# Sparse mixture of experts: the stores of each step's products go from the sync queue to ScalarE's own queue

## The chip, the cores and the metric

One core of one Trainium2 chip. The metric is the device time of one execution in microseconds (us); lower is better. A core has five engines with an instruction stream each: TensorE (PE; its weight loads are listed as PEld), VectorE (DVE), ScalarE (ACT), GpSimd (POOL) and the sync engine (SP), which here only issues DMAs. The streams meet through semaphores.

## The reference, cut to what matters

Four residual layers act on x of 8 x 256 tokens with 128 features: a relative-position attention, a sparse mixture of 8 experts (top 2), a cross attention, and a mixture of 16 experts with a shared one. The change is in the second layer:

```python
def _L0_ffn_ref(x, Wr, W1, W2, W3):          # x is layernormed
    gate_logits = xf @ Wr
    w, idx = jax.lax.top_k(gate_logits, TOP_K)           # TOP_K = 2, NUM_EXPERTS = 8
    w = jax.nn.softmax(w, axis=-1)
    comb = jnp.sum(w[:, :, None] * jax.nn.one_hot(idx, NUM_EXPERTS, dtype=w.dtype), axis=1)
    h = jnp.einsum('nc,ech->neh', xf, W1)                # HIDDEN = 192
    g = jnp.einsum('nc,ech->neh', xf, W3)
    y = jnp.einsum('neh,ehc->nec', jax.nn.silu(h) * g, W2)
    out = jnp.einsum('nec,ne->nc', y, comb)
```

## The kernel before

The layers follow one another, and each engine runs one program per layer; a layer's programs are generators, and the layer before calls `next(ahead[...])` at chosen points to run pieces of the next one early. Two such joints matter here. The first steps of the sparse mixture run inside the last batches of the first attention (up to about 248 us in the profile), and pieces of the second attention run inside the mixture's steps (`ahead_at`: sync at steps 8 and 23, ScalarE and TensorE from step 17 on). Between two layers stands the end of a block, at which all engines meet.

**The sparse mixture** (`routed_experts`) sorts tokens by expert. The 2048 tokens come in two halves (`PARTS = 2`). For each half the router's logits and a ranking give every token two slots; GpSimd scatters the token's normalized row into a table `slots` in HBM with 16 indirect DMAs (`scatter`, each counting up the semaphore `scattered`). A half's table is 23 tiles of 128 slots, and each tile belongs to one expert, whose offset TensorE reads into registers (`load_owners`, line 1302). The tiles are worked in steps of two (`STEPS`): 12 steps a half, the last of each half with one tile, 24 in all, and `SECOND = 12`. One step s is

- `load(s)` on the sync queue: `slots` to `xt`, four buffers (`LOADS = 4`), released by TensorE's `turn(s - 4)`; the first load of a half waits for all scatters of that half;
- `turn(s)` on TensorE (line 1294) into one PSUM bank, `input_turned(s)` on ScalarE (line 1191);
- `up(s)` on TensorE (line 1312), `tanhs(s)` on ScalarE (line 1198), `hidden(s)` on VectorE (lines 1120 and 1124);
- `turn_hidden(s)` on TensorE (line 1322), `hidden_turned(s)` on ScalarE (line 1205);
- `down(s)` on TensorE (line 1334) into one PSUM bank `y`, and `out(s)` on ScalarE (line 1211), which copies it to `ys`, two buffers;
- `store(s)` on the sync queue (line 954): `ys[s % 2]` to the table `slots_out` in HBM, counting up `y_out[s % 2]`, for which `out(s + 2)` waits.

The parts of a step are staggered: when TensorE works on `up(s)`, it turns the hidden rows of step s - 1 and runs `down(s - 2)`; ScalarE runs in the same order, with `out(s - 2)` at the end of its round. TensorE's order in one round is `up(s)`, `turn(s + 2)`, `turn_hidden(s - 1)`, `down(s - 2)`, and then a piece of the next layer where there is one. At the joint of the two halves (s = 12) the first half is drained first: `turn_hidden(11)`, `down(10)`, `down(11)`, `load_owners(1)`, and only then `turn(12)`, `turn(13)`. The sync queue has its own order there: `store(10)`, `load(12)`, `load(13)`, `store(11)`, `load(14)`, `load(15)`. At s = 8 the sync queue also issues the ten loads of the second attention's weights, behind `store(6)`; at s = 23 it issues the four key-mask DMAs of that attention (line 1495), between `store(21)` and `store(22)`.

GpSimd gathers each token's two product rows from `slots_out` (line 906), the first gather of a half behind all stores of that half, and VectorE adds them to X (`combine`, at steps 15, 17, 19 and 21 for the first half, the rest in the attention). For step 3 and 4 ScalarE also copies the router's logits and ranks of the second half, from which the indices of its scatters come.

Of the kernel before, what the change touches and what calls it, by code (L numbers as in the profile page):

```python
# [30 lines left out]
def after(eng, sem, count):  # L31

    if not (isinstance(count, int) and count <= 0):
        eng.wait_ge(sem, count)
# [734 lines left out]
def routed_experts(nc, ctx, X, ident, bank, d, ahead, ahead_at):  # L769
# [5 lines left out]
    TILES = (2 * P * PART + (P - 1) * E) // P  # L775
    STEPS = [(h, j, min(2, TILES - j)) for h in range(PARTS) for j in range(0, TILES, 2)]
    N = len(STEPS)
    first = [sum(n for _, _, n in STEPS[:s]) for s in range(N + 1)]
    PAD = 6
    LOADS = 4  # L780
    ROW = 2 * HID

    def sb(name, shape, dt=F32, during=ctx):
        return during.enter_context(nc.sbuf_tensor("m0_s_" + name, shape, dt))

    def sem(name):
        return ctx.enter_context(nc.semaphore("m0_" + name))

    slots = nc.dram_tensor("m0_slots", [PARTS * TILES * P, D], F32).ap()
    slots_out = nc.dram_tensor("m0_slots_out", [PARTS * TILES * P, D], F32).ap()  # L790
# [41 lines left out]
    ys = sb("ys", [P, 2, 2, D])  # L832
# [28 lines left out]
    hT_full, hidT_ready, y_full, ys_ready = sem("hT_full"), sem("hidT_ready"), sem("y_full"), sem("ys_ready")  # L861
    y_out = [sem("y_out0"), sem("y_out1")]
# [4 lines left out]
    def turn_fill(k):  # L867
        return 2 * k + k // 2

    def logits_fill(k):  # L870
        return 2 * k + 1 + k // 2

    def rank_fill(h):
        return 5 * h + 4
# [12 lines left out]
    def rows_of(table, tile, n):  # L887

        return table[P * tile:P * (tile + n), :].rearrange("(n p) d -> p n d", p=P)
# [36 lines left out]
    def sync_program(sp):  # L926
        def clear(h, tile):
            n = min(CLEARED, TILES - tile)
            sp.dma_start(rows_of(slots, TILES * h + tile, n), zeros[:].unsqueeze(1).to_broadcast([P, n, D])
                         ).then_inc(cleared[h], 16)  # L930

        sp.dma_start(Wr[:], d["m0_Wr"]).then_inc(router_in, 16)
        sp.dma_start(rows[:], d["m0_before"]).then_inc(router_in, 16)
        sp.dma_start(tables[:], d["m0_tables"].unsqueeze(0).to_broadcast([P, E * E + E + TILES])).then_inc(router_in, 16)
        yield
        sp.wait_ge(zeros_set, 1)
        for tile in range(0, TILES, CLEARED):
            clear(0, tile)
            yield
        sp.dma_start(W[:], d["m0_Wgu"]).then_inc(w_in, 16)  # L940
        for tile in range(0, TILES, CLEARED):
            clear(1, tile)

        def load(s):
            h, j, n = STEPS[s]
            if j == 0:
                sp.wait_ge(scattered, 16 * 2 * PART * (h + 1))
            after(sp, turned_full, s - LOADS + 1)
            sp.dma_start(xt[:, s % LOADS, 0:n, :], rows_of(slots, TILES * h + j, n)).then_inc(x_in[s % LOADS], 16)

        def store(s):
            h, j, n = STEPS[s]
            sp.wait_ge(ys_ready, s + 1)
            sp.dma_start(rows_of(slots_out, TILES * h + j, n), ys[:, s % 2, 0:n, :]).then_inc(y_out[s % 2], 16)

        for s in range(LOADS):
            load(s)
        yield
        sp.dma_start(Wd[:].rearrange("k (e f) -> k e f", f=ROW)[:, :, 0:2 * D], d["m0_Wd"]).then_inc(wd_in, 16)
        for s in range(N):  # L960
            if s == SECOND:
                store(s - 2)
                load(s)
                load(s + 1)
                store(s - 1)
                load(s + 2)
                load(s + 3)
            elif 2 <= s != SECOND + 1:
                store(s - 2)
            if s + LOADS < N and not SECOND - LOADS <= s < SECOND:  # L970
                load(s + LOADS)
            if s in ahead_at["sync"]:
                next(ahead["sync"])
        for s in range(N - 2, N):
            store(s)

    SECOND = N // PARTS

# [183 lines left out]
    def scalar_program(act):  # L1162
        def normalize(k):
            act.wait_ge(rstd_ready, 2 * k + 2)
            for t in range(T):
                ins = nc.scalar.activation(xn[:, T * k + t, :], X[:, (T * k + t) * D:(T * k + t + 1) * D], ACT.Identity,
                                           bias=shift[:, t:t + 1], scale=rstd[:, t:t + 1])
            ins.then_inc(xn_ready, 1)

        def turned_input(k):  # L1170
            act.wait_ge(route_full, turn_fill(k) + 1)
            nc.scalar.copy(xnT[:], route[:]).then_inc(route_read, 1)

        def logits(k):
            act.wait_ge(route_full, logits_fill(k) + 1)
            act.wait_ge(pads, 2)
            nc.scalar.copy(lg[:, :, 0:E], route[:, 0:T * E].rearrange("p (t e) -> p t e", e=E)).then_inc(route_read, 1)

        def gate(k):
            act.wait_ge(gate_in, k + 1)  # L1180
            nc.scalar.activation(th[:], diff[:], ACT.Tanh, scale=0.5).then_inc(gate_out, 1)

        def ranks(h):
            act.wait_ge(route_full, rank_fill(h) + 1)
            nc.scalar.copy(rank[:], route[:, 0:(PART + 1) * E].rearrange("p (t e) -> p t e", e=E)).then_inc(route_read, 1)

        def input_turned(s):
            n = STEPS[s][2]
            act.wait_ge(turned_full, s + 1)
            after(act, up_full, first[max(s - 2, 0)])  # L1190
            nc.scalar.copy(xT[:, s % 3, 0:n * P], turned[:, 0:n * P]).then_inc(xT_ready, 1)

        def tanhs(s):
            for i in range(STEPS[s][2]):
                n = first[s] + i
                act.wait_ge(up_full, n + 1)
                after(act, hid_ready, n - 3)
                nc.scalar.activation(tanh[:, n % 4, :], products[n % 3][:, 0:HID], ACT.Tanh, scale=0.5
                                     ).then_inc(tanh_ready, 1)

        def hidden_turned(s):
            n = STEPS[s][2]
            act.wait_ge(hT_full, s + 1)
            after(act, y_full, s - 1)
            nc.scalar.copy(hidT[:, s % 2, 0:2 * n * P], hT[0:HALF, 0:2 * n * P]).then_inc(hidT_ready, 1)

        def out(s):
            n = STEPS[s][2]
            act.wait_ge(y_full, s + 1)
            after(act, y_out[s % 2], 16 * (s // 2))  # L1210
            nc.scalar.copy(ys[:, s % 2, 0:n, :], y[:, 0:n * P].rearrange("p (n d) -> p n d", d=D)).then_inc(ys_ready, 1)

        for k in range(3):
            normalize(k)
            yield
            turned_input(k)
            yield
            logits(k)
            yield
            gate(k)  # L1220
            yield
            if k == 1:
                ranks(0)
                yield
        input_turned(0)
        input_turned(1)
        yield
        for s in range(N):
            if s == SECOND:
                hidden_turned(s - 1)  # L1230
                out(s - 2)
                out(s - 1)
                input_turned(s)
                input_turned(s + 1)
            if s == 3:
                logits(3)
            if s == 4:
                ranks(1)
            tanhs(s)
            if s == 2:  # L1240
                turned_input(3)
            if s == 4:
                gate(3)
            if s + 2 < N and not SECOND - 2 <= s < SECOND:
                input_turned(s + 2)
            if s >= 1 and s != SECOND:
                hidden_turned(s - 1)
            if s >= 2 and not SECOND <= s < SECOND + 2:
                out(s - 2)
            if s == 1:  # L1250
                normalize(3)
            if s in ahead_at["scalar"]:
                next(ahead["scalar"])
        hidden_turned(N - 1)
        next(ahead["scalar"])
        out(N - 2)
        out(N - 1)

    def tensor_program(pe):
# [94 lines left out]
        for s in range(N):  # L1354
# [21 lines left out]
            if s in ahead_at["tensor"]:  # L1376
# [6 lines left out]
        next(ahead["tensor"])  # L1383

    programs = dict(sync=sync_program(nc.sync), gpsimd=gpsimd_program(nc.gpsimd), vector=vector_program(nc.vector),
                    scalar=scalar_program(nc.scalar), tensor=tensor_program(nc.tensor),
                    gather=gather, combine=combine, x_new=x_new, route_read=route_read)

# [1371 lines left out]
```

## Time and profile before

| | |
|---|---|
| median of 3 runs | 624.98 us (624.72 to 629.5) |
| the profiled execution | 626.05 us, of which the span of its instructions is 624.2 us |
| TensorE busy | 543.6 us (87%) |
| VectorE busy | 422.7 us (68%) |
| ScalarE busy | 386.6 us (62%) |
| GpSimd busy | 262.5 us (42%) |
| mean granted TensorE clock | 0.953 of full speed |
| the sparse mixture's 24 steps | about 244 to 338 us of the span |

A busy share is a mean over the whole span; the steps of the mixture lie in a stretch of some 94 us. Times in the rows are counted from the span's start. A row's bracket gives how long the engine had been idle before it and what ended the idling.

### The profile page before, as it was taken

Reading aid. Unit: us, or ns where it says so; the run is one execution under the profiler, and the core shown is the slowest. Engines: PE = TensorE matmul, PEld = TensorE weight load, DVE = VectorE, ACT = ScalarE, POOL = GpSimd, SP = SyncE. Lnnn points to the kernel's source line nnn. Section 1 sums busy time; section 2 is a strip of 40 time slices with the busy share of each in tenths; the row PEclk is TensorE's granted clock in tenths of the full one; section 3 lists DMA queues with packets and bytes.
Section 4 is the critical chain, followed back from the end, with each engine's and each line's share of the span. In section 5 each row is a group of like instructions: output and inputs, shape, how many; then the busy total and the mean of one; then the engine's idle time right before and its main releaser. Section 6 shows DMA issues by size and latency. Waiting matters only on the chain. (4 is left out here: it accounts for less than half of the span.)

```text
span 624.2 us, 11815 instructions
## 1 busy us (share of the span) xinstructions
PE 543.6 (87%) x3456; PEld 378.2 (61%) x3456; DVE 422.7 (68%) x1474; ACT 386.6 (62%) x828; POOL 262.5 (42%) x249
## 2 busy tenths in 40 slices
PE   3778798888888877895997999999999887999997
PEld 2446566565565555674785666666666555676764
DVE  3286667658666775670664788888888774878863
ACT  3567677767765544662675687778678753455443
POOL 5255554645642881374543603130121402554543
PEclk9699999899988888996999899999999998999999
DMA  9899999797984992445333302210410101000000
GB/s 274 236 341 297 293 308 320 233 323 227 285 253 155 297 335 88 102 145 144 92 91 81 77 2 56 47 43 19 127 35 1 35 1 39 1 18 0 19 18 17
DMA packets 106990, 85.46 MB, mean 137 GB/s; under 512 B 7440, under 2 KB 102672, under 8 KB 106800
## 3 DMA queue, kind: packets, MB, share of 16 engines
q1 hardware_dynamic: 103728, 79.91, 43.6%
q0 software_dynamic: 2192, 4.72, 2.5%
q8 instruction: 30, 0.49, 0.3%
q14 instruction: 32, 0.26, 0.1%
q10 hardware_dynamic: 1008, 0.08, 0.1%
HBM read 39.86 MB, written 36.44 MB: 122 GB/s over the span
## 5 line engine op out<-in xcount | busy, mean ns | idle before, releaser
L273 POOL TENSOR_TENSOR a_Tm<-a_T,a_rowmax 128x512 f32<-128x512 f32 (+1 forms) x58 | 85.1, 1469 | 94.2 <-DVE a_rowmax L348 91.7
L1612 DVE TENSOR_REDUCE a_nmax<-bank 128x2 f32<-128x512 f32 x128 | 87.3, 696 | 21.2 <-PE bank L1837 14.0
L1734 ACT ACTIVATE a_PT<-bank 128x512 f32<-128x512 f32 x128 | 73.9, 608 | 37.3 <-PE bank L1854 37.2
L348 DVE CUSTOM_DVE_ANT_0 a_T<-bank,a_tr 128x128 f32<-128x128 f32 (+1 forms) x256 | 75.2, 353 | 22.5 <-PE bank L645 22.2
L495 ACT COPY a_qe<-bank 128x512 f32<-128x512 f32 x96 | 54.5, 594 | 32.2 <-PE bank L634 29.8
L2518 PE MATMUL bank<-m_s_xparts,m_s_parts 128*128 128x512 f32 x216 | 67.7, 449 | 1.0 <-PEq L2003 0.9
L503 ACT ACTIVATE a_PT<-bank 128x512 f32<-128x512 f32 x96 | 54.5, 606 | 16.2 <-PE bank L654 15.5
L1854 PE MATMUL bank<-a_qm,a_kmask 128*128 128x256 f32 x256 | 62.9, 328 | 1.7 <-DVE a_qm L1621 0.8
L2200 POOL TENSOR_TENSOR m_s_hid<-m_s_scaled,m_s_bcS 128x512 f32<-128x512 f32 x32 | 41.2, 1292 | 49.9 <-DVE m_s_scaled L2338 43.1
L654 PE MATMUL bank<-identity,a_Tm 128*128 128x128 f32 x384 | 55.4, 282 | 7.6 <-ACT a_PT L503 4.2
L1854 PEld LDWEIGHTS bank<-a_qm,a_kmask 128*128 128x128 f32 x256 | 42.3, 191 | 27.0 <-issue 17.6
L1837 PE MATMUL bank<-a_kmask,a_qst 128*128 128x512 f32 x128 | 55.2, 432 | 2.8 <-DVE a_nmax L1612 1.7
L654 PEld LDWEIGHTS bank<-identity,a_Tm 128*128 128x128 f32 x384 | 46.4, 145 | 17.9 <-issue 8.2
L2518 PEld LDWEIGHTS bank<-m_s_xparts,m_s_parts 128*128 128x128 f32 x216 | 41.0, 194 | 19.3 <-issue 12.3
L634 PE MATMUL bank<-a_ErM,a_qst 128*128 128x512 f32 x96 | 43.7, 485 | 9.1 <-DVE a_kst L331 4.2
L645 PE MATMUL bank<-a_kmask,a_qst 128*128 128x512 f32 x96 | 40.7, 479 | 11.7 <-DVE a_rowmax L348 11.5
L1871 PE MATMUL bank<-a_PT,a_vaug 128*32 128x256 f32 x512 | 40.3, 390 | 1.6 <-ACT a_PT L1734 1.6
L2417 ACT ACTIVATE m_s_tanh<-bank 128x512 f32<-128x512 f32 x36 | 21.5, 598 | 31.6 <-PE bank L2518 30.8
L1008 POOL DMA_INDIRECT m_slots<-m_s_xn,m_s_index x32 | 32.3, 1009 | 18.8 <-DVE m_s_index L1097 9.9
L331 DVE SCALAR_TENSOR_TENSOR a_qst<-bank,a_bqR,a_high 128x256 fp32r<-128x256 f32 x32 | 14.0, 479 | 36.8 <-ACT a_high L470 36.8
L906 POOL DMA_INDIRECT m_s_xn<-m_slots_out,m_s_index x32 | 31.4, 980 | 16.6 <-issue 8.7
L1312 PE MATMUL bank<-m_s_W,m_s_xT 128*128 x92 | 37.5, 528 | 0.8 <-DVE m_s_hid L1124 0.8
(215 smaller groups left out, 1139.1 us busy)
## 6 DMA issues: line engine op xcount, KB each, us to landing
relative_scores<-a_qe SPq DMA_DIRECT2D x32, 512.0 KB
a_tr<-relative_scores SPq DMA_DIRECT2D x32, 512.0 KB, 6.0
relative_scores<-a_qe SPq DMA_DIRECT2D x32, 256.0 KB, 4.7
a_tr<-relative_scores SPq DMA_DIRECT2D x32, 256.0 KB, 4.1
a_kmask<-a_kst SPq DMA_DIRECT2D x64, 128.0 KB, 4.0
m_s_xt<-m_slots SPq DMA_DIRECT2D x22, 128.0 KB, 2.8
m_slots_out<-m_s_ys SPq DMA_DIRECT2D x22, 128.0 KB, 1.9
m_slots<-m_s_zeros SPq DMA_DIRECT2D x6, 384.0 KB, 5.2
```

Of the source, the lines that this page charges most:

```text
L273: nc.gpsimd.tensor_tensor(Tm[:, g % 2, :, c], T[:, g % 2, :, c], rowmax[:, g % 2, t, :].unsqueeze(2).to_broadcast([P, HH, P * (t + 1)]), A ...
L348: ins = nc.vector.tensor_tensor_reduce(out=T[:, g % 2, hh, c], in0=src[:, k * n:k * n + n], in1=tr[:, g, hh, c], scale=1.0, scalar=LOWEST, ...
L495: nc.scalar.copy(to, src).then_inc(ring_read, 1)
L503: nc.scalar.activation(to, ttb[(g + f) % 2][:].rearrange("p (h i) -> p h i", i=P), ACT.Exp, scale=SCALE).then_inc(pt_ready, 1)
L634: nc.tensor.matmul(to[:], qst[:, p, g, t * P:t * P + P], er, start=True, stop=True).then_inc(ring_full, 1)
L654: ins = nc.tensor.transpose(ttb[(g + f) % 2][:, hh * P:hh * P + P], Tm[:, g % 2, hh, f * P:f * P + P], ident[:])
L1612: nc.vector.tensor_reduce(nmax[:, g % 2, f // 2, c:c + QUAD + 1:QUAD], score_bank(u, f)[:].rearrange("p (h j) -> p h j", j=S), AX.X, ALU.m ...
L1734: nc.scalar.activation(PT[:, g % 2, f].rearrange("p j i -> p (j i)"), stb[f % 2][:], ACT.Exp, scale=SCALE).then_inc(pt_ready, 1)
L1837: nc.tensor.matmul(score_bank(G * b + g, f)[:], qst[:, p, g, t * P:t * P + P], kmask[p][:, 2 * k:2 * k + 2, g, :], start=True, stop=True). ...
L1854: ins = nc.tensor.matmul(stb[f % 2][:, jt * S:jt * S + S], kmask[p][:, f, g, jt * P:jt * P + P], qm[:, g % 2, :], start=True, stop=True)
L2200: nc.gpsimd.tensor_tensor(hid[:, n % (LAG + 1), :], scaled[:, m % 2, :], bcS[:, m % 2, :], ALU.mult).then_inc(hid_weighed, 1)
L2518: ins = nc.tensor.matmul(to, parts[:, which, wp, i, :], x[:, xp, :], start=(n == 0), stop=(n == 2))
```

## The change

The 24 stores leave the sync program. ScalarE issues each one itself, right behind its copy `out(s)`, after a wait for that copy. What is left on the sync queue are the loads, the ten weight loads at s = 8 and the key-mask DMAs at s = 23; at the joint of the halves it issues `load(12)` to `load(15)` in a row.

```diff
-        def store(s):
-            h, j, n = STEPS[s]
-            sp.wait_ge(ys_ready, s + 1)
-            sp.dma_start(rows_of(slots_out, TILES * h + j, n), ys[:, s % 2, 0:n, :]).then_inc(y_out[s % 2], 16)
-
         for s in range(LOADS):
             load(s)
         yield
         sp.dma_start(Wd[:].rearrange("k (e f) -> k e f", f=ROW)[:, :, 0:2 * D], d["m0_Wd"]).then_inc(wd_in, 16)
         for s in range(N):
             if s == SECOND:
-                store(s - 2)
-                load(s)
-                load(s + 1)
-                store(s - 1)
-                load(s + 2)
-                load(s + 3)
-            elif 2 <= s != SECOND + 1:
-                store(s - 2)
+                for i in range(s, s + LOADS):
+                    load(i)
             if s + LOADS < N and not SECOND - LOADS <= s < SECOND:
                 load(s + LOADS)
             if s in ahead_at["sync"]:
                 next(ahead["sync"])
-        for s in range(N - 2, N):
-            store(s)
...
             act.wait_ge(y_full, s + 1)
             after(act, y_out[s % 2], 16 * (s // 2))
             nc.scalar.copy(ys[:, s % 2, 0:n, :], y[:, 0:n * P].rearrange("p (n d) -> p n d", d=D)).then_inc(ys_ready, 1)
+            h, j, _ = STEPS[s]
+            act.wait_ge(ys_ready, s + 1)
+            act.dma_start(rows_of(slots_out, TILES * h + j, n), ys[:, s % 2, 0:n, :]).then_inc(y_out[s % 2], 16)
```

## Rows read from the trace of the kernel before

**Rows 1.** Busy time by stretch; columns: stretch, its length, engines, clock, DMA.

```profile
core 0: us, PE busy (x) PEld busy (x) DVE busy (x) ACT busy (x) POOL busy (x), PEclk, DMA share, GB/s
260.00:280.00 20.00, 20.00 (x129) 15.78 (x128) 14.16 (x53) 12.62 (x36) 11.22 (x12) 1.00 0.40 118
280.00:300.00 20.00, 12.98 (x56) 9.25 (x55) 3.45 (x10) 5.58 (x16) 10.08 (x11) 0.66 0.49 139
...
298.00:299.00 1.00, 1.00 (x4) 0.75 (x3) 0.43 (x3) 0.67 (x2) 0.86 (x1) 0.50 0.24 66
```

**Rows 2.** Timeline of the sync queue; columns: start, duration, instruction, count, idle.

```profile
277.23 0.47 SPq L1479 DMA_DIRECT2D a_WqR<-in_WqR_dram  x1
...
282.83 0.94 SPq L954 DMA_DIRECT2D m_slots_out<-m_s_ys  x2
...
286.68 0.36 SPq L954 DMA_DIRECT2D m_slots_out<-m_s_ys  x1
...
289.85 0.40 SPq L949 DMA_DIRECT2D m_s_xt<-m_slots  x1
...
290.29 2.29 SPq L949 DMA_DIRECT2D m_s_xt<-m_slots  x1
```

**Rows 3.** Timeline of ScalarE at the end of the first half.

```profile
282.87 0.58 ACT L1205 COPY m_s_hidT<-bank 96x512 f32<-96x512 f32 x1
286.28 0.37 ACT L1211 COPY m_s_ys<-bank 128x256 f32<-128x256 f32 x1 [2.83 <-DMA m_slots_out<-m_s_ys]
```

**Rows 4.** Timeline of TensorE in the same stretch.

```profile
282.67 1.06 PE L1334 MATMUL bank<-m_s_Wd,m_s_hidT 96*128 x8
...
286.89 2.05 PE L1334 MATMUL bank<-m_s_Wd,m_s_hidT 96*128 x8 [2.87 <-ACT m_s_ys L1211]
...
293.73 0.69 PE L1294 MATMUL bank<-identity,m_s_xt 128*128 128x128 f32 x2 [2.96 <-DMA m_s_xt<-m_slots]
```

**Rows 5.** Timelines of GpSimd and the sync queue: last scatters, first loads.

```profile
236.69 0.96 POOL L1008 DMA_INDIRECT m_slots<-m_s_xn,m_s_index  x1 [0.30 <-issue]
...
238.92 1.91 SPq L949 DMA_DIRECT2D m_s_xt<-m_slots  x4
...
284.59 0.96 POOL L1008 DMA_INDIRECT m_slots<-m_s_xn,m_s_index  x1 [0.30 <-issue]
```

**Rows 6.** Line 1302; then line 949's landings at 289.85, and at 238.9 to 240.4.

```profile
L1302 PEldq TENSOR_LOAD <-m_s_owner x2: 2280/2329/2378, 241.0 to 289.9; - x2
...
DMA to landing us min/median/max: 3.8/3.8/3.8
...
DMA to landing us min/median/max: 2.1/2.2/2.2
```

**Rows 7.** Timeline at the kernel's start, both queues.

```profile
1.68 0.45 ACTq L448 DMA_DIRECT2D a_bqR<-in_bqR_dram  x1
1.75 0.44 SPq L164 DMA_DIRECT2D a_WkR<-in_WkR_dram  x1
```

**Rows 8.** Timeline of ScalarE: steps 4, 8 and 19 with its idle times.

```profile
261.88 0.22 ACT L1185 COPY m_s_rank<-bank 128x72 f32<-128x72 f32 x1 [0.53 <-PE bank L1284]
...
274.24 0.33 ACT L1198 ACTIVATE m_s_tanh<-bank 128x192 f32<-128x192 f32 x1 [0.27 <-PE bank L1312]
...
276.43 0.37 ACT L1211 COPY m_s_ys<-bank 128x256 f32<-128x256 f32 x1 [0.31 <-PE bank L1334]
...
320.12 0.47 ACT L1716 ACTIVATE a_full<-bank,a_bqR 128x256 f32<-128x256 f32 x1 [0.49 <-PE bank L1821]
```

**Rows 9.** Timelines of ScalarE, TensorE, the sync queue and GpSimd at the mixture's end.

```profile
332.46 0.37 ACT L1211 COPY m_s_ys<-bank 128x256 f32<-128x256 f32 x1 [0.31 <-PE bank L1334]
332.73 0.38 ACT L1707 COPY a_xnT<-bank 128x256 f32<-128x256 f32 x1
...
333.25 1.10 PE L1821 MATMUL bank<-a_xnT,a_WqR 128*128 128x256 f32 x4 [0.39 <-ACT a_xnT L1707]
333.31 2.45 SPq L1495 DMA_DIRECT2D a_kmask<-a_kst  x4
...
338.21 0.53 POOL L1544 MEMSET a_nmax<- 128x512 f32 x1 [18.07 <-POOLq L1391]
```

## Prediction

> **What bounds the kernel now.** I number the 24 steps of the sparse mixture 0 to 23; steps 0 to 11 are the first half of the tokens, 12 to 23 the second, and I write load(s), store(s), up(s), down(s), ys(s) for a step's parts. Three readings set the argument.
>
> First, the busy table by stretch [rows 1]. From 260 to 280 us TensorE is busy 20.00 of 20.00 us at full clock: these steps end when TensorE ends, whatever the queues do. From 280 to 300 us it is busy 12.98 us at a clock of 0.66. The hole between the halves is where a change of queues can matter.
>
> Second, who is late in that hole. The sync queue started the ten weight loads of the next stage at 277.23 and got to store(7) only at 282.83 [rows 2]. The buffer of ys is two deep, so ScalarE's copy ys(9) waited 2.83 us for that store to land and began at 286.28, though ScalarE was free at 283.45 [rows 3] and down(9) ended at 282.67 + 1.06 = 283.73 [rows 4]. down(10) followed at 286.89 [rows 4], and down(11) behind it. On the sync queue store(10) stands ahead of load(12), so load(12) was issued at 289.85 [rows 2], and TensorE took it up at 293.73 after 2.96 us of idling for it [rows 4].
>
> Third, what load(12) needs: all 16 scatters of the second half, the last issued by GpSimd at 284.59. In the first half the same pair of events is 236.69 (last scatter) and 238.92 (load(0)), 2.23 us apart [rows 5]. So the data were there at 284.59 + 2.23 = 286.82, and load(12) stood 3.0 us behind stores that have nothing to do with it.
>
> **The change, part by part.**
>
> *Removed:* 24 stores and their waits from the sync queue. The loads of the first half now run ahead of ScalarE by the four-deep buffer, and the weight loads go out earlier, as soon as load(11) is out; both are used later, so nothing is gained there. Steps 2 to 11 are TensorE's own time [rows 1]: zero. What is gained lies in the hole. ys(9) can start at about 283.8. With its own store behind it (below), down(10) begins near 284.4 (a copy of 0.37 us, and 0.24 us from its end to the matmul, as at 286.28 to 286.89), takes 1.1 at full clock, and down(11) begins near 286.1. TensorE's register load of the tile owners then takes 2.33 us [rows 6] and is over near 288.8. So load(12), not the drain of the first half, becomes last: it is issued at 286.82 plus what the scatters themselves are late (0.1, below), 286.9.
>
> *From issue to TensorE:* 293.73 - 289.85 = 3.88 us before, landing 3.8 us [rows 6]. In the first half it landed in 2.2 us [rows 6]. The slow one overlaps the register load (289.9 to 292.3), with load(13)'s issue stretched to 2.29 us at the same moment [rows 2]. In the new order the register load (286.4 to 288.8) again lies over load(12), so I take 3.88: turn(12) at 290.8, a gain of 2.9 us. Bounds: 2.2 us of landing gives 289.2, a gain of 4.5; a scatter that lands 1.5 us later than in the first half gives 1.4. Every later step hangs on turn(12) (the second half's gathers wait for store(11), which is earlier too), so it moves the end one for one.
>
> *Added:* on ScalarE, 24 times, a wait for its own copy and a DMA issue. A store's issue on SP starts 0.03 us behind the copy (286.28 + 0.37 to 286.68) and takes 0.36 us [rows 2, 3]; the only issues of this ScalarE queue in the trace, at the kernel's start, take 0.45 us while SP issues as well in 0.44 us [rows 7]. I take 0.36 to 0.45, so 0.43 to 0.52 us of ScalarE's time per step with the gaps. Where it falls:
> - Steps 2 to 11 and 14 to 16: ScalarE idles 0.27 us after ys, and twice 0.31 us more in the step [rows 8]. The first tanh of the next step is some 0.2 us late, the second not at all; TensorE needs neither at once. Zero.
> - The chain to the scatters: store(0) stands ahead of the router's logits and store(1) ahead of the ranks, behind which ScalarE idled 0.53 us [rows 8]. 0.1 us, bounds 0 and 0.3. This goes one for one onto load(12), and is in the 286.9.
> - Steps 17 to 21, where the attention's projections share ScalarE: one idle of 0.49 us a step, right behind ys [rows 8]. The issue fits; 5 times 0 to 0.05: zero.
> - Step 23: behind ys(21) comes the copy of the attention's turned input at 332.73, 0.27 us after the start of ys(21), and TensorE waited for it (0.39 us, 333.25) [rows 9]. Now it comes after the copy's 0.37, 0.03 and 0.36 to 0.45 us: 333.25 to 333.3, so 0.5 us late. The projection, the copies behind it, ys(22), down(23) and ys(23) follow in one chain to the block's end, which GpSimd leaves at 338.21 [rows 9]. Cost 0.5 us. It is 0.4 at least; if this issue has to stand behind one of the four key-mask issues that SP makes at about the same time (2.45 / 4 = 0.61 us each [rows 9]), it is 1.1.
> - store(22) lies beside down(23); store(23) ends the block in place of SP's, at the same distance: zero.
>
> The profile's rows on issuing from two queues at once are these: ScalarE 0.45 us and SP 0.44 us, side by side, neither stretched [rows 7]. By the Trainium skill (Perfetto Trace Analysis, "DMA Instruction — HWDGE") the two sequencers share one descriptor generator and an issue includes a wait for its lock. By that rule the store of step 21 would wait for the key-mask issue beside it, and the tail would come out at the far end of its bound.
>
> *The attention's key-mask DMAs* leave SP about 2 us earlier relative to the stage, but TensorE's first scores start behind the block's end at 338.2, so nothing comes of it. After the block's end nothing changes; it shifts as a whole.
>
> Sum: -2.9 + 0.5 = -2.4 us. The profiled execution took 626.05 us (span 624.2), 1.07 over the median 624.98; so 623.65 against its own time and 622.6 against the median.
>
> **Rivals.**
>
> *The gain is given back (no effect).* The hole may be held by something the rows hide, such as the scatter's landing: load(12) came right behind store(10)'s issue, which shows that the data were there by 289.85, not since when. Then turn(12) stays near 293.7 and the tail's 0.5 us remains: 625.5. Against it: the 2.23 us of the first half, and no other wait in the hole. By the Trainium skill (DMA: Bandwidth & Descriptors, Issuing engines are not separate DMA queues) a second issuing engine saves the sequencer's issue time alone; by that rule this rival would hold. The rows speak against it here, since the time comes from load(12) no longer standing behind a store that waits, not from the issue's 0.36 us. Chance 0.16.
>
> *A livelier restart.* TensorE's granted clock was 0.50 (1.2 of 2.4 GHz) still at 298 to 299 [rows 1], five us after turn(12), though it ran nearly without a pause. If the shorter idling before turn(12) keeps the clock up, or load(12) lands in 2.2 us, about 2 us more is saved (at most half of those five us): 619 to 621. Against it: TensorE would still idle some four us ahead of turn(12), as it did before, when it went into the second half at 1.2 GHz. Chance 0.12.
>
> *Slower: ScalarE becomes the bound.* The mechanism is the price c of one issue on ScalarE. In steps 17 to 21 there is room for 0.49 - 0.04 = 0.45 us; beyond it each of five steps grows by c - 0.45, and the tail costs c + 0.04. Against the 2.9 us gained this decides from 5(c - 0.45) + c + 0.04 = 2.9, c = 0.85 us. At c = 1.2 us: 3.75 + 1.24, and 0.39 in each of the three plain steps of the second half (room 0.89 - 0.07), 6.2 in all, less 2.9: +3.3 us, 628.3. At load(13)'s 2.29 us it would be over +14. For it: issues of 2.29 us exist on SP. Against it: the other issues in these rows take 0.36 to 0.61, ScalarE's own 0.45. Chance 0.12, 627 to 631 and beyond.
>
> **How the numbers follow.** The forecast, 0.60, with its bounds -1 to -4 us: 621 to 624. The range of 8 in 10 takes in the first two rivals and leaves out the slower one and the edge of the fast one: 619.0 to 626.5. About 1% (6.2 us) is what a measurement of this kernel tells from no change; faster than that is only an edge of the second rival, 0.03, slower only the far part of the third, 0.03, and 0.94 lies between.
>
> **What the profile after would show.** ys(9) begins near 283.8 with no wait for a store; load(12) is issued near 286.9 and turn(12) starts near 290.8; ScalarE's issues last 0.36 to 0.45 us; the steps from 260 to 280 and 300 to 320 keep their length; the copy at 332.73 comes 0.5 us later relative to turn(12), and the block ends at 335.8 in place of 338.2. It is wrong if load(12) still waits for the scatters beyond 288, if ScalarE's issues exceed 0.85 us, or if TensorE waits in the steps where it did not.

## Result: 622.99 us, a ratio of 0.9935, and the profile after

The changed kernel takes 622.99 us (median of nine runs, 621.36 to 624.30) against 626.93 us for nine runs of the kernel before; the ratio is 0.9935, with a 95% interval of 0.991 to 0.996. That is 0.65% faster, clear of noise, inside the forecast's range of 619.0 to 626.5 us and inside the 1% to which it gave a chance of 0.94. The 3.9 us between the two medians are more than the 2.4 us forecast, and the interval's lower end is 2.5 us. Against the median shown ahead of the prediction it is 2.0 us less. The profiled execution took 624.18 us, span 622.4, where before it was 626.05 and 624.2: 1.8 us less.

The first thing to read is where the mixture begins, since the code ahead of it is the same. ScalarE's first tanh of step 0 starts at 248.70 before and 249.45 after, so the profiled execution of the changed kernel came into the mixture 0.75 us late. Counted from there it gained 1.8 + 0.75 = 2.55 us. All distances below are taken inside the mixture for that reason.

ScalarE in the changed kernel at the end of the first half (start, duration, and in brackets the idle time before and its cause):

```profile
284.56 0.37 ACT L1198 COPY m_s_ys<-bank 128x256 f32<-128x256 f32 x1 [0.31 <-PE bank L1324]
284.96 0.37 ACTq L1201 DMA_DIRECT2D m_slots_out<-m_s_ys  x1
...
287.66 0.27 ACT L1198 COPY m_s_ys<-bank 128x128 f32<-128x128 f32 x1 [0.95 <-PE bank L1324]
287.95 0.34 ACTq L1201 DMA_DIRECT2D m_slots_out<-m_s_ys  x1
```

TensorE, GpSimd and the sync queue in the same stretch:

```profile
285.17 1.13 PE L1324 MATMUL bank<-m_s_Wd,m_s_hidT 96*128 x8
...
286.94 0.68 PE L1324 MATMUL bank<-m_s_Wd,m_s_hidT 96*128 x4 [0.64 <-ACT m_s_ys L1198]
...
291.15 0.69 PE L1284 MATMUL bank<-identity,m_s_xt 128*128 128x128 f32 x2 [3.53 <-DMA m_s_xt<-m_slots]
...
285.35 0.96 POOL L995 DMA_INDIRECT m_slots<-m_s_xn,m_s_index  x1 [0.30 <-issue]
...
290.30 0.99 POOL L906 DMA_INDIRECT m_s_xn<-m_slots_out,m_s_index  x1 [1.91 <-DMA m_slots_out<-m_s_ys]
...
288.92 3.32 SPq L949 DMA_DIRECT2D m_s_xt<-m_slots  x5
```

The reader is to see three things. ys(9), at 284.56, waits 0.31 us for TensorE, where it waited 2.83 us for a store [rows 3]. down(10) and down(11) are over by 287.62, so the first half is drained early. And TensorE still idles 3.53 us ahead of turn(12), since load(12) was issued only at 288.92, 3.57 us after the start of the last scatter; the first half's pair was 2.23 us apart [rows 5].

The register load of the owners and the landing of load(12) in the changed kernel:

```profile
L1292 PEldq TENSOR_LOAD <-m_s_owner x2: 2279/2324/2369, 241.8 to 287.1; - x2
...
DMA to landing us min/median/max: 2.2/2.2/2.2
```

The price of an issue on ScalarE's queue, over all 24 stores, and the landing of the stores:

```profile
L1201 ACTq DMA_DIRECT2D m_slots_out<-m_s_ys x24: 338/366/389, 258.4 to 335.7; - x24
...
DMA to landing us min/median/max: 1.8/1.8/3.4
```

At the end of the mixture, answering to [rows 8, 9], ScalarE, TensorE and GpSimd:

```profile
317.31 0.37 ACTq L1201 DMA_DIRECT2D m_slots_out<-m_s_ys  x1
317.77 0.47 ACT L1706 ACTIVATE a_full<-bank,a_bqR 128x256 f32<-128x256 f32 x1 [0.49 <-PE bank L1811]
...
330.11 0.37 ACT L1198 COPY m_s_ys<-bank 128x256 f32<-128x256 f32 x1 [0.31 <-PE bank L1324]
330.51 0.37 ACTq L1201 DMA_DIRECT2D m_slots_out<-m_s_ys  x1
330.92 0.37 ACT L1697 COPY a_xnT<-bank 128x256 f32<-128x256 f32 x1 [0.44 <-ACT m_s_ys L1198]
...
331.44 1.10 PE L1811 MATMUL bank<-a_xnT,a_WqR 128*128 128x256 f32 x4 [0.92 <-ACT a_xnT L1697]
...
336.46 0.53 POOL L1534 MEMSET a_nmax<- 128x512 f32 x1 [18.42 <-POOLq L1381]
```

In steps 17 to 21 the issue fills the 0.49 us in which ScalarE idled anyway: the bracket at 317.77 is the same as before the change, and the DMA stands inside it. At the turned input there is no such hole: the copy at 330.92 starts 0.81 us after ys(21), where it was 0.27, and TensorE waits 0.92 us for it in place of 0.39.

**A ruler for all kernels.** From each profiled execution I take: S, the start of the second half's last scatter; turn(12); ys(12), the first copy of products of the second half; and the block's end, where GpSimd starts clearing `a_nmax`. From step 0's tanh to S it is 35.9 us before and after, and 35.8 to 36.1 in all the others. The table is worked out from starts in the timelines, in us.

| kernel | S to load(12) issued | S to turn(12) | turn(12) to ys(12) | ys(12) to block's end | ratio to the kernel before, 95% interval |
|---|---|---|---|---|---|
| before | 5.26 | 9.14 | 10.23 | 34.25 | 1 |
| changed | 3.57 | 5.80 | 10.47 | 34.84 | 0.9935 (0.991 to 0.996) |
| e1 changed, again | 3.39 | 5.65 | 9.55 | 34.81 | 0.9922 (0.9894 to 0.9951) |
| e2 loads first | 2.64 | 7.95 | 9.16 | 34.24 | 0.9948 (0.9919 to 0.9977) |
| e3 weights early | 2.25 | 5.65 | 10.45 | 34.25 | 0.9907 (0.9869 to 0.9945) |
| e4 send late | 3.27 | 5.51 | 9.66 | 34.30 | 0.9928 (0.9902 to 0.9954) |
| e5 owners early | 2.26 | 5.33 | 10.70 | 34.81 | 0.9930 (0.9903 to 0.9958) |
| e6 owners, weights early | 3.23 | 7.37 | 10.48 | 34.24 | 0.9925 (0.9894 to 0.9956) |
| e7 owners early, send late | 2.24 | 5.36 | 10.56 | 34.28 | 0.9923 (0.9893 to 0.9954) |
| e8 two issues a store | 4.22 | 6.46 | 9.79 | 37.06 | 0.9987 (0.9958 to 1.0016) |
| e9 memset early | 2.26 | 5.38 | 9.45 | 34.27 | 0.9958 (0.9928 to 0.9988) |
| e10 joint only | 2.47 | 6.33 | 9.27 | 34.25 | 0.9950 (0.9922 to 0.9979) |

Each ratio is to runs of the kernel before from the same group (medians 626.65 us for e1 to e4, 627.5 for e5 to e8, 625.44 for e9 and e10) and is not the quotient of the two medians. Two of e3's twelve runs, 625.15 and 626.13 us, count as slow and are left out of its ratio, while its median of 622.76 us is of all twelve.

Before and after in this ruler: 5.80 - 9.14 = -3.34 us at turn(12), +0.24 to ys(12), +0.59 to the block's end: -2.51 us in all. What follows the block's end took 286.0 us before and 285.9 after. The second profile of the changed kernel, e1, gives 5.65 - 9.14 = -3.49, -0.68 and +0.56: -3.6 us. The ratio of the runs stands for some 4 us, but its interval reaches down to 0.4%, 2.5 us. The start of step 0's tanh lay anywhere from 245.2 to 249.5 us in these twelve profiles, ahead of any line that the experiments touch, so the whole time can't tell half a microsecond, and the ruler can.

### The profile page after: what moved, and what is told of

Same layout as the page of the kernel before. It is cut to its first block and busy times, and to the rows that moved or that the text cites. A ratio compares the mean times of both kernels' runs of the same rounds, so it can differ in the third digit from the quotient of the medians.

```text
span 622.4 us, 11815 instructions
## 1 busy us (share of the span) xinstructions
PE 542.5 (87%) x3456; PEld 377.3 (61%) x3456; DVE 422.8 (68%) x1474; ACT 386.5 (62%) x828; POOL 262.5 (42%) x249
## 5 line engine op out<-in xcount | busy, mean ns | idle before, releaser
L2317 DVE SCALAR_TENSOR_TENSOR m_s_gated<-m_s_tanh,bank 128x512 f32<-128x512 f32 x36 | 24.6, 684 | 19.1 <-ACT m_s_tanh L2407 19.0
```

## Experiments

**e1, the changed kernel again**, unaltered, as a yardstick.

> The changed kernel unaltered, as the yardstick of this group. My theory (the stores on the sync queue held up load(12) at the joint of the halves, the rest is tail cost) and its rivals expect the same: about 0.9935 of the time before (0.991 to 0.996), some 4 us less by the nine runs, 2.5 us less by the profile's span counted from the mixture's first tanh.

Measured: 622.08 us, ratio 0.9922 (0.9894 to 0.9951). turn(12) at S + 5.65, as in the changed kernel's first profile (5.80), and ys(12) to the block's end 34.81 against 34.84. What differs between two profiles of the same code is turn(12) to ys(12), 9.55 and 10.47; the last section comes back to that.

**e2, the order at the joint alone.** The kernel before, with

```diff
             if s == SECOND:
-                store(s - 2)
                 load(s)
                 load(s + 1)
-                store(s - 1)
                 load(s + 2)
                 load(s + 3)
+                store(s - 2)
+                store(s - 1)
```

> The kernel before with one thing altered: at the joint the sync queue issues load(12) to load(15) ahead of store(10) and store(11); all stores stay on the sync queue, store(7) stays behind the weight loads. My theory: load(12) is issued near 287 to 288 in place of 289.85, but ys(9) still waits 2.8 us, down(11) still ends near 290.3 and TensorE's register load (2.3 us) follows it, so turn(12) starts near 292.5: a gain of about 1.2 us (0.5 to 2). Rival one (the order at the joint is the whole cause): about 3 us of gain, turn(12) near 291. Rival two (it is ScalarE's own queue that matters): no gain.

Measured: 622.22 us, ratio 0.9948 (0.9919 to 0.9977). In the trace of e2, the sync queue, the register load and TensorE:

```profile
285.50 1.95 SPq L949 DMA_DIRECT2D m_s_xt<-m_slots  x4
...
L1302 PEldq TENSOR_LOAD <-m_s_owner x1: 2418/2418/2418, 288.2 to 288.2; - x1
...
285.24 2.05 PE L1334 MATMUL bank<-m_s_Wd,m_s_hidT 96*128 x8 [2.96 <-ACT m_s_ys L1211]
...
290.81 0.45 PE L1294 MATMUL bank<-identity,m_s_xt 128*128 128x128 f32 x1 [1.69 <-issue]
```

load(12) goes out at S + 2.64, 2.6 us sooner than before and 0.4 us behind the earliest in the table. But down(10) still waited 2.96 us for ys(9), the register load began only at 288.2 and ended at 290.6, and turn(12) followed 0.2 us later, its wait put down to TensorE's own issuing and no longer to a DMA. So undoing load(12)'s wait for store(10) gains 9.14 - 7.95 = 1.2 us at turn(12), the 1.2 that my theory gave. The other 2 us of the gain hang on ys(9) and the register load, and so on the late store(7); e3 tests that.

**e3, the weight loads alone.** The kernel before, with

```diff
-        steps = dict(combine=(15, 17, 19, 21), sync=(8, 23), vector=range(15, 23), scalar=range(17, 24),
+        steps = dict(combine=(15, 17, 19, 21), sync=(1, 23), vector=range(15, 23), scalar=range(17, 24),
```

> The kernel before with one thing altered: the ten weight loads of the second attention are issued at step 1 in place of step 8, while the sync queue has nothing to store; all stores stay on the sync queue in their old order. My theory: ys(9) begins near 283.8 without a wait, store(10) is issued near 286, load(12) right behind it as soon as the scatters have landed, turn(12) starts as early as in the changed kernel (3.3 us earlier than before), and with no ScalarE issue ahead of the turned input the tail costs nothing: 3.0 us less than before (2 to 4), 0.5 us less than the changed kernel. Rival (the gain needs the loads on a queue of their own): less than 1 us of gain.

Measured: 622.76 us, ratio 0.9907 (0.9869 to 0.9945). The profile of e3, ScalarE, the register load and TensorE:

```profile
283.56 0.37 ACT L1211 COPY m_s_ys<-bank 128x256 f32<-128x256 f32 x1 [0.31 <-PE bank L1334]
...
L1302 PEldq TENSOR_LOAD <-m_s_owner x1: 2372/2372/2372, 286.2 to 286.2; - x1
...
290.05 0.69 PE L1294 MATMUL bank<-identity,m_s_xt 128*128 128x128 f32 x2 [3.35 <-DMA m_s_xt<-m_slots]
```

All stores are still on the sync queue, in their old places between the loads, and turn(12) starts at S + 5.65, the same as in e1. ys(12) to the block's end is 34.25 us, as before the change. So no second queue is needed for the gain: one number in a tuple that takes the ten weight loads out from between two stores does the same, and without the 0.6 us at the tail. The rival that the loads need a queue of their own is out. By whole times e3 and the changed kernel can't be told apart (their intervals overlap).

**e4, the price at the tail.** The changed kernel, with the issue of store(21) moved:

```diff
-            h, j, _ = STEPS[s]
+            if s != N - 3:
+                send(s)
+
+        def send(s):
+            h, j, n = STEPS[s]
             act.wait_ge(ys_ready, s + 1)
...
         hidden_turned(N - 1)
+        send(N - 3)
```

> The changed kernel with one thing altered: ScalarE issues store(21) not right behind ys(21) but behind the attention's turned input and the last hidden copy of step 23. My theory: the turned input follows ys(21) after 0.27 us as before and no longer after 0.81 us, and the block ends 0.5 us earlier relative to turn(12) than in the changed kernel: 0.5 us faster than it. Rival (the tail is held by something else, the copy's lateness is absorbed): the same time as the changed kernel and the same distance from turn(12) to the block's end.

Measured: 622.36 us, ratio 0.9928 (0.9902 to 0.9954). In e4's trace the turned input is back at 0.27 us behind ys(21), with the DMA behind it:

```profile
326.63 0.37 ACT L1198 COPY m_s_ys<-bank 128x256 f32<-128x256 f32 x1 [0.31 <-PE bank L1329]
326.90 0.38 ACT L1702 COPY a_xnT<-bank 128x256 f32<-128x256 f32 x1
327.08 0.37 ACTq L1205 DMA_DIRECT2D m_slots_out<-m_s_ys  x1
```

ys(12) to the block's end is 34.30 us in place of 34.81 and 34.84: the 0.5 us are the one issue ahead of the turned input. The other 0.05 would fit the last store, at the block's end.

**e5, the register load out of the joint.** In all the traces so far turn(12) came 0.2 us or, with the load under way, 1.4 to 1.7 us after the end of TensorE's register load. e5 is the changed kernel with

```diff
                 down(s - 1)
-                load_owners(1)
                 turn(s)
...
+            if s == 9:
+                load_owners(1)
             if s >= 1:
                 up(s)
```

> The changed kernel with one thing altered: TensorE's register load of the second half's owners (2.3 us) is taken out of the joint and done at the start of step 9. In five traces that have it at the joint, turn(12) starts 1.4 to 1.6 us after its end whenever load(12) is issued while it runs, and 5.5 to 5.8 us after the last scatter's start. Theory A (the register load holds up the DMAs under way): turn(12) now starts about 2.2 us (scatter landing) plus 2.2 us (load landing) after the last scatter's start, some 4.5 us, 1.2 us sooner than in the changed kernel, and the queues stand still for 2.3 us at step 9 instead, which the 3.5 us that the first half ends early cover: 1.2 us faster than the changed kernel. Theory B (the DMAs are as slow by themselves): turn(12) stays 5.5 to 5.8 us after the last scatter, no gain.

Measured: 622.69 us, ratio 0.9930 (0.9903 to 0.9958). turn(12) at S + 5.33: neither the 4.5 of the one theory nor clearly the 5.5 to 5.8 of the other. load(12) was issued at S + 2.26, 1.1 to 1.3 us sooner than in the changed kernel's two profiles; but it then took 3.0 us to land in place of 2.2, and the second load's issue was stretched. The sync queue's loads and their landings in e5:

```profile
L949 SPq DMA_DIRECT2D m_s_xt<-m_slots x2: 377/948/1519, 285.2 to 285.6; - x2
...
DMA to landing us min/median/max: 3.0/3.1/3.3
```

So something holds back the DMAs in that stretch even with the register load gone, and the issue's gain went into the landing. The section on the prediction comes back to it.

**e6, weights and owners early.** e3 and the edit of e5 together.

> The kernel before with two alterations: the ten weight loads at step 1 in place of step 8, and TensorE's register load at the start of step 9; all stores stay on the sync queue. Theory A: as in e5 turn(12) starts about 4.5 us after the last scatter, and the tail has no ScalarE issue in it, so 1.7 us faster than the changed kernel and some 5 us faster than before. Theory B: the time of e3, 0.5 us faster than the changed kernel.

Measured: 622.40 us, ratio 0.9925 (0.9894 to 0.9956). turn(12) at S + 7.37, 1.7 us later than in e3: load(12) was issued at S + 3.23 behind store(10) and took 4.1 us to land. Theory A expected 4.5 and is refuted here; theory B expected e3's 5.65 and missed as well.

**e7, owners early and store(21) late.** The edits of e5 and e4 together.

> The changed kernel with two alterations: the register load at the start of step 9 and store(21) issued behind the attention's turned input. Theory A: turn(12) about 4.5 us after the last scatter, turned input 0.27 us behind the start of ys(21): 1.7 us faster than the changed kernel, level with e6. Theory B: 0.5 us faster than the changed kernel, as e4.

Measured: 622.02 us, ratio 0.9923 (0.9893 to 0.9954). S + 5.36 as e5, and 34.28 us to the block's end as e4. The two edits add up as they should; the gain over the changed kernel is 0.44 + 0.56 = 1.0 us in those two columns, less than its runs can tell.

**e8, two issues a store.** The changed kernel, with

```diff
-            act.dma_start(rows_of(slots_out, TILES * h + j, n), ys[:, s % 2, 0:n, :]).then_inc(y_out[s % 2], 16)
+            to = rows_of(slots_out, TILES * h + j, n)
+            if n == 2:
+                for i in range(2):
+                    act.dma_start(to[:, i:i + 1, :], ys[:, s % 2, i:i + 1, :]).then_inc(y_out[s % 2], 16)
+            else:
+                for i in range(2):
+                    f = slice(i * D // 2, (i + 1) * D // 2)
+                    act.dma_start(to[:, :, f], ys[:, s % 2, 0:n, f]).then_inc(y_out[s % 2], 16)
```

and the waits for `y_out` doubled.

> The changed kernel with each store split into two DMAs of half the bytes, so that ScalarE issues 48 and gives up about 0.37 + 0.05 + 0.37 = 0.8 us a step. The rival of the prediction in which ScalarE becomes the bound had 0.45 us of room in steps 17 to 21 and 0.82 us in the others: it expects 5 times (0.8 - 0.45) = 1.7 us more there and 0.4 us more in the tail, 2.1 us slower than the changed kernel. The opposite view (TensorE needs ScalarE's results some 0.8 us later than they come, so that a late round costs nothing) expects only the tail: 0.4 us slower, with steps 17 to 20 still 3.70 us long.

Measured: 625.42 us, ratio 0.9987 (0.9958 to 1.0016), so the gain is gone. Of e8, one of steps 17 to 21 on ScalarE:

```profile
317.30 0.41 ACT L1198 COPY m_s_ys<-bank 128x256 f32<-128x256 f32 x1
...
321.19 0.41 ACT L1198 COPY m_s_ys<-bank 128x256 f32<-128x256 f32 x1
321.63 0.81 ACTq L1204 DMA_DIRECT2D m_slots_out<-m_s_ys  x2
322.55 0.47 ACT L1713 ACTIVATE a_full<-bank,a_bkR 128x256 f32<-128x256 f32 x1 [0.94 <-DVE a_qst L1595]
```

ys to ys is 3.89 us in place of 3.70 (316.90 to 320.61 in the changed kernel), and ys no longer waits for TensorE: ScalarE is the bound of these steps. ys(12) to the block's end is 37.06 us, 2.2 more than 34.84; the rival gave 2.1, the opposite view 0.4. So the rival of the prediction was a real mechanism with about the room that the idle times showed; one issue fits, two don't.

**e9, GpSimd's memset ahead of the scatters.** The kernel of e7, with

```diff
         next(ahead["gpsimd"])
-        scatter(1, range(PART))
         next(ahead["gpsimd"])
+        scatter(1, range(PART))
```

> The kernel of e7 with one thing altered: GpSimd clears the second attention's value buffer (1.8 and 0.2 us) ahead of the second half's scatters, where it idles about 10 us, and no longer behind them. In e5 and e7 turn(12) starts 5.3 us after the last scatter's start, 0.9 us later than the 2.2 us of the first half's scatter plus 2.2 us of its load, and load(13)'s issue takes 1.5 us. Theory A (the memset in the wake of the scatters holds up their completion or the DMAs behind them): 4.5 us, 0.8 us faster than e7. Theory B (the memset has nothing to do with it): 5.3 us as in e7 and the same time.

Measured: 623.35 us, ratio 0.9958 (0.9928 to 0.9988). turn(12) at S + 5.38: the memset has nothing to do with the slow stretch.

**e10, only the joint.** The changed kernel, with ScalarE issuing the stores of steps 7 to 11 alone and the sync program's `store(s - 2)` back for the others:

```diff
+            if s >= 2 and s - 2 not in OWN:
+                store(s - 2)
...
+    OWN = range(N // PARTS - 5, N // PARTS)
...
+            if s not in OWN:
+                return
             h, j, _ = STEPS[s]
             act.wait_ge(ys_ready, s + 1)
```

> The changed kernel with one thing altered: ScalarE issues only the stores of steps 7 to 11; those of steps 0 to 6 and 12 to 23 are back on the sync queue. My theory (what is gained is gained at the joint, and ScalarE's issue costs only at the turned input of step 23): turn(12) starts 5.5 to 5.8 us after the last scatter as in the changed kernel, the turned input 0.27 us behind the start of ys(21), so the block's end is 0.5 us closer to turn(12): 0.5 us faster than the changed kernel, some 0.9925 of the time before. Rival (the split helps in every step, as the changed kernel's nine runs gained 3.9 us and its profile only 2.6): 1 us or more slower than the changed kernel, with longer steps in the second half.

Measured: 622.69 us, ratio 0.9950 (0.9922 to 0.9979). The tail came out as expected (34.25 us, the same as before the change). turn(12) did not: S + 6.33, 0.5 to 0.7 us later than in the changed kernel. load(12) was issued at S + 2.47 and took 3.8 us to land. The rival's longer steps are not there.

None of e3 to e10 is told from the changed kernel by its runs, except e8, whose interval (0.9958 to 1.0016) lies all but wholly above the changed kernel's.

## Why the prediction was right, and which of its steps missed

Times in this list are moved back by the 0.75 us at which the changed kernel's profile came in late.

- **The cause.** That load(12) stood behind stores which waited for store(7), and store(7) behind the weight loads, is shown from both ends: e2 takes the last link away and gets 1.2 of 3.3 us, e3 takes the first away and gets 3.5. ys(9) was forecast at 283.8 and came at 283.81, down(10) at 284.4 (284.42), down(11) at 286.1 (286.19), the end of the register load at 288.8 (288.7).
- **load(12)'s issue: missed.** The step "it is issued at 286.82 plus what the scatters themselves are late (0.1, below), 286.9" gave S + 2.3; measured 3.57 and 3.39 us (288.17 for 286.9). By the prediction's own sign, "if load(12) still waits for the scatters beyond 288", this step failed, by 0.2 us. The first half's 2.23 us between scatter and load was not the right row for this place: there the last scatter's DMA packets end 1.88 us behind its start, here 3.05 and 2.87 us. That is half of the rival "no effect" (the scatter's landing holds the hole), but it took back 1.3 us and not the whole.
- **Its landing: missed the other way.** The step "I take 3.88" measured 2.23 us from issue to TensorE (288.92 to 291.15). The two misses, +1.3 and -1.65 us, nearly cancel, and turn(12) came 3.34 us sooner than before where 2.9 was forecast. That they cancel was luck as far as the prediction goes: it had no reason for either, and the sum could have come out otherwise, as e6 and e10 show (turn(12) at S + 7.37 and 6.33). The register load, over which the prediction laid load(12) to explain the 3.88 us, is no explanation either: e5, e6, e7 and e9 have no register load there and still take 3.1 to 4.1 us from issue to TensorE, while e1 and e4 issue load(12) in the middle of it and take 2.2 to 2.3.
- **ScalarE's issue: 0.36 to 0.45 us** forecast, 0.37 measured (0.34 to 0.39 over all 24). It cost nothing in the plain steps (2.84 us from ys(12) to ys(13), before and after) and nothing in steps 17 to 21 (3.70 us both).
- **The chain to the scatters:** 0.1 us forecast, 35.89 and 35.90 us from the first tanh to S: zero.
- **The tail: 0.5 us** forecast; the turned input came 0.54 us later behind ys(21), and 0.59 us is the whole difference to the block's end. e4 and e10 give it back. The far end of that bound, 1.1 us, did not come: the issue of store(21) (330.51 to 330.88) lay beside one of the key-mask issues of the sync queue (330.21 to 330.80) and took 0.37 us, as its neighbours did, and the four key-mask issues took 2.45 us, as before. The Trainium skill (Perfetto Trace Analysis, "DMA Instruction — HWDGE") has an issue wait for a shared generator's lock; no such wait shows in this row.
- **The second queue.** The Trainium skill (DMA: Bandwidth & Descriptors, "Issuing engines are not separate DMA queues") says that a second issuing engine saves only the time of issuing. The experiments agree in this sense: e3 has the whole gain at turn(12), 3.5 us, with one queue. What the second queue took away was an order, not a shortage of issuing.
- **The clock: not in the sum.** turn(12) to ys(12) grew by 0.24 us in this profile and shrank by 0.68 us in e1, the same code. The rival of the livelier restart expected about 2 us from a shorter idle time or from a load that lands in 2.2 us. The load did land in 2.2 us, but it was issued late, and the last section shows what the clock did.
- **Slower, ScalarE as the bound:** its mechanism is real (e8), its condition, 0.85 us an issue, was not met at 0.37. Its last figure is mis-added: at 2.29 us an issue its own terms give 9.2 + 2.3 + 4.4 less 2.9, so +13 us and not over +14.

Together: -3.34 + 0.24 + 0.59 = -2.5 us, forecast -2.9 + 0.5 = -2.4. The agreement to 0.1 us is luck: e1 gives -3.6 by the same ruler, the medians some 4. The causes and the two signs were right, and the sizes at the joint are good to about 1 us.

**The slow stretch of DMAs at the joint.** From S, turn(12) took 5.3 to 5.8 us in seven profiles and 6.3 to 7.4 in e6, e8 and e10, against 4.4 to 4.5 for an undisturbed scatter and load; sometimes the first load is issued late, sometimes one issue takes 1.4 to 2.3 us, sometimes the landing takes 3 to 4. The register load (e5) and GpSimd's memset (e9) aren't its cause, and it was there before the change (load(13)'s 2.29 us in [rows 2]).

The DMA packets in the traces show what goes with it. Among the DMA queues the profile lists one called `q8 instruction`, which moves single packets of 16 KB, and in each of the twelve profiles one of them, lasting 0.9 to 1.7 us, falls at the joint. Its line (packets, MB, share of the 16 engines) from S to load(12)'s issue in the changed kernel, from load(12)'s issue to turn(12) before the change, and the same in e5:

```profile
q8 instruction: 1, 0.02, 2.4%
...
q8 instruction: 1, 0.02, 2.7%
...
q8 instruction: 1, 0.02, 2.8%
```

The moment at which it starts goes with the DMA that is slow (us from S, worked out from the packets and starts in the traces):

| profiles | the packet starts | the last scatter's packets end | load(12) issued | issue to turn(12) | longest load issue |
|---|---|---|---|---|---|
| changed, e1, e4, e8 | 0.7 to 1.4 | 2.8 to 3.7 | 3.3 to 4.2 | 2.2 to 2.3 | 0.5 |
| e3, e5, e7, e9 | 2.3 to 2.9 | 1.9 | 2.2 to 2.3 | 3.1 to 3.4 | 1.5 to 1.8, load(13) |
| e10 | 3.2 | 2.1 | 2.5 | 3.9 | 1.7, load(14) |
| e6 | 4.8 | 1.9 | 3.2, behind store(10) | 4.1 | 1.4, load(14) |
| before | 5.9 | 2.0 | 5.3 | 3.9 | 2.3, load(13) |
| e2 | 6.0 | 2.1 | 2.6 | held by the register load | 0.5 |

So a packet beside the scatter goes with a late issue and a quick landing, and one beside the loads with an issue in time and a slow landing. This is the split that the prediction missed. From 240 us on the twelve traces have 1269 DMA issues of ScalarE and the sync queue; 52 take more than 0.9 us, and each of the 52 overlaps such a packet, though these packets fill only 5.6% of the time. The reverse does not hold: 36 of the 88 packets that meet an issue lengthen none of them to 0.9 us. All this is found in the traces and not by an experiment. No run moved the packet, so that it causes the slow DMAs is likely and not shown, and what decides when it comes stays open.

## What to carry to other kernels

Where one queue carries both loads and stores, look for the wait that stands ahead of a load which needs nothing of it, and follow it back to what delayed that wait first; here it was a bundle of unrelated weight loads, and moving the bundle (one number) is worth as much as a second queue. An engine that computes can issue DMAs for nothing exactly where it already idles, and the idle time behind the copy is its room: 0.49 us held one issue of 0.37, not two; a place without such a hole, with a consumer right behind, pays for all of it. When profiles differ by more than the change is worth, measure from an event inside the stage.

## What the runs showed of the hardware that was not expected

**An earlier restart can be a slower one.** Busy time and granted clock by stretch, in the changed kernel:

```profile
288.00:290.00 2.00, 0.00 (x0) 0.00 (x0) 0.00 (x0) 0.00 (x0) 0.33 (x2) 1.00 0.17 50
290.00:292.00 2.00, 0.69 (x2) 0.29 (x2) 0.00 (x0) 0.12 (x1) 1.40 (x2) 0.65 0.76 213
292.00:294.00 2.00, 1.60 (x4) 1.16 (x5) 0.00 (x0) 0.62 (x2) 1.49 (x2) 0.50 0.65 179
...
296.00:298.00 2.00, 2.00 (x6) 1.07 (x5) 0.98 (x3) 0.70 (x2) 1.39 (x3) 0.64 0.37 99
```

and in e2, where turn(12) starts at 290.81:

```profile
290.00:292.00 2.00, 0.66 (x2) 0.29 (x3) 0.00 (x0) 0.37 (x1) 0.00 (x0) 0.50 0.14 37
292.00:294.00 2.00, 1.98 (x5) 1.39 (x6) 0.00 (x0) 0.37 (x1) 1.28 (x2) 0.50 0.35 100
294.00:296.00 2.00, 2.00 (x8) 1.12 (x8) 1.35 (x4) 1.10 (x4) 1.61 (x2) 0.88 0.34 101
```

In the changed kernel the clock is at 2.4 GHz to 290, with TensorE idle since 287.62, and falls to 1.2 GHz just ahead of turn(12) at 291.15, so that 6.3 us of the work behind turn(12) run at 1.2 GHz. In e2 it had fallen long before, at 284.2, while down(10) still waited, and only 3.7 us of that work do. turn(12) to ys(12) is 10.47 us in the one and 9.16 in the other, and over the twelve profiles it follows this share: 9.55 for 4.4 us at the low level (e1), 10.23 for 5.8 (before), 10.70 for 6.8 (e5), some 0.5 us for each further microsecond. That is up to 1.5 us, nearly half of what the change gains at turn(12), and it differs by 0.9 us between two profiles of the same code (10.47 and 9.55), so it is chance as far as the change goes.

**Issues that last four times as long.** At the joint single issues of the sync queue took 1.4 to 2.3 us (1.52 in e5's row above) where their neighbours took 0.4 to 0.5, with no wait that the profile names. All of them overlap a 16 KB packet of the queue `q8 instruction`, as told above.
